# An attention and expert layer on one core: modulation's products on column groups, Q's weights first, beta's turn and two exponentials in other places

## The chip, the cores and the metric

The kernel runs on one core of a Trainium2 chip. The metric is the device time of one execution in microseconds. Before the change three runs gave 2202.17, 2202.97 and 2204.27; the median is 2202.97. One more execution was recorded by the profiler.

## The reference

A block with adaptive layer norm: a modulation vector per batch element shifts, scales and gates an attention layer and a layer of experts. 16 batch elements of 256 tokens of 256 channels, all float32.

```python
mod = (_silu(c) @ wmod).reshape(B, 6, 1, -1)          # c: 16 x 256, wmod: 256 x 1536
sa, ca, ga, sb, cb, gb = ...                           # six parts of 256
ga = (2 * (ga >= 0) - 1) * max(abs(ga), 0.25)          # gb the same
h = _layernorm(x) * (1 + ca) + sa
x = x + ga * attn(h)      # 16 heads of 128; q, k, v, gate projections; chunks of 64 with a decay mask;
                          # beta = softplus(h @ b_w.T + b_b) scales v; q and k are normalised
h = _layernorm(x) * (1 + cb) + sb
x = x + gb * ffn(h)       # routing: softmax, top 6 of 16 experts, weights summed to one; plus a shared expert
```

## The kernel before

Tokens come in eight supertiles of 512 (four tiles of 128). The first phase is the attention: N = 128 steps n, four tiles to one of 32 pairs (head group of four heads, supertile). In a step PE (TensorE) projects Q, K and V of a tile, scores and attends with the tile before, turns Q and K (transposes), and in the second tile of four projects the gate, in the third the output. Weights are split into a rounded high part and the rest (hi and lo), so one projection is six matmuls of 512 columns. ACT (ScalarE) makes squares, copies of turned Q and K, hi parts and the gate's silu; DVE (VectorE) adds the biases (`add_bias`), masks, makes lo parts and the guard of the norms; POOL (GpSimd) raises to powers and scales. The second phase is the experts; the change does not touch it.

Each engine runs its own list in the order in which the code writes it; they meet at semaphores alone. Side work is put into the steps by `plan()`: each step has two places, `side[n, 0]` (between Q's and K's projection on PE) and `side[n, 1]` (at the step's end). Every engine does its part of a task at that place in its own order, tasks of a place in the order in which they were put there. The tasks that matter here:

- `stats`, `norm`, `turn`, `split`: the layer norm of a coming supertile; `turn` on ACT is the scaling by the modulation (two operations for each half), `split` makes its hi part on ACT and its lo part on DVE.
- `beta`: eight small matmuls on column groups and ACT's copy to `small`; `zturn`: PE turns `small`, DVE adds the bias; then the softplus: `exp` (ACT, a table load), `one` (DVE), `log` (ACT, a table load, and another that brings silu's table back), `soft` and `sum` (DVE).
- `lturn`, `prob`, `pick`, `weigh`, `wturn`: the routing; `prob` is ACT's exponential with the same two table loads.
- `prep` and `tile`: weights of later head groups and of the experts, transposed on PE, copied by ACT (hi), subtracted by DVE (lo), stored by DMA. `plan()` puts them into every place that `free` (L106) allows, in order.

The modulation is made in two products. The first (`mod_product(0, ...)`, L755) needs the first third of wmod and comes before anything else on PE; the second (L934) comes at the end of step 1. wmod is the stationary operand there and the turned silu(c), 16 columns, the moving one. Head group 0's weights are transposed in the beginning by `boot_chunk` into the PSUM banks of `boot_ps` (L210); `boot_part` copies them on ACT and DVE. O's two halves go at the end of step 1, and the second product waits for DVE's part of the first half (L933), whose bank it takes. SP issues the transfers in the order of its own list.

```python
                    pe.wait_ge(boot_lo, 9)
                    mod_product(1, s_ps, late_wmod)
```

Of the kernel before, what the change touches and what calls it, by code (L numbers as in the profile page):

```python
# [7 lines left out]
ACT = mybir.ActivationFunctionType  # L8
AX = mybir.AxisListType

P = 128
H = 256
KC = H // P
B = 16
# [53 lines left out]
def plan():  # L68
# [32 lines left out]
    for q in range(NQ - 1):  # L101
        for a in range(2):
            n = 32 * q + 18 + 4 * a
            first_norm(2 * (q + 1) + a, *((n + u, p) for u, p in ((0, 0), (1, 0), (1, 1), (2, 0), (2, 1), (2, 1), (3, 0),
                                                                  (4, 0), (4, 1), (5, 0), (5, 1), (6, 1))))
    free = lambda n, p: (n % TS, p) != (1, 1) and not any(t[0] in CHUNKS or t[:2] == ("split", "f") for t in side[n, p])  # L106
    for g in range(1, NG):
# [25 lines left out]
def build(nc, x, q_w, q_b, k_w, k_b, v_w, v_b, b_w, b_b, og_w, o_w, o_b, gate_w, w13, w2, sw13, sw2, c, wmod, out):  # L133
    ctx = ExitStack()
    with ctx:
# [13 lines left out]

        small_wt, silu_t = sb("small_wt", [P, KC, NH + E]), sb("silu_t", [P, KC, B])  # L150
        small = sb("small", [P, P])
        beta = sb("beta", [P, NT, NH])
# [76 lines left out]
        c_ready, t_ready, t_copied = sem("m_silu"), sem("m_turned"), sem("m_copied")  # L229
        mod_ready, gained = sem("m_mod"), sem("m_gained")  # L230
        boot_turned, boot_hi, boot_lo, boot_stored = sem("boot_turned"), sem("boot_hi"), sem("boot_lo"), sem("boot_stored")
# [84 lines left out]
        def _(sp):  # L316
# [132 lines left out]
            wmod_p = wmod.rearrange("(c p) n -> p c n", p=P)  # L449
            for h in range(KC):  # L450
                sp.dma_start(raw[Q][h][:, :], wmod_p[:, h, 0:512]).then_inc(wmod_loaded[0], 16)
            boot_nat = [nat[0][:, :], nat[1][:, :], gate[:, 0:2, :].rearrange("p a n -> p (a n)"),
                        gate[:, 2:4, :].rearrange("p a n -> p (a n)"), acc[:, 0, :]]
            for kind in range(5):
                sp.dma_start(boot_nat[kind].rearrange("p (h n) -> p h n", h=KC if kind == O else HG), natural(kind, 0))\
                  .then_inc(boot_loaded[kind], 16)
                if kind == V:
# [166 lines left out]
        def _(pe):  # L624
# [32 lines left out]
            def do(task):  # L657
# [18 lines left out]
                elif kind == "zturn" or kind == "lturn":  # L676
                    misc = chunk(task)
                    pe.wait_ge(small_copied, small_at[small_of(task)] + 1)
                    if task == ("zturn", 0):
                        pe.wait_ge(boot_lo, 5)  # L680
                    pe.transpose(misc[:, 0:P], small[:, :], ident).then_inc(side_filled, 1)
                elif kind == "x1":
# [72 lines left out]
            mod_product(0, proj_ps[1], [raw[Q]])  # L755
            boot_nat = [nat[0][:, :], nat[1][:, :], gate[:, 0:2, :].rearrange("p a n -> p (a n)"),
# [12 lines left out]

            for h in range(KC):  # L770
                do(("turn", "a", 0, h))
            for kind in (Q, K):
                for h in range(KC):
                    boot_chunk(kind, h)
            boot_chunk(V, 0)
# [132 lines left out]
            for n in range(N + 2):  # L908
# [20 lines left out]
                if n < 2:  # L929
                    for h in range(KC):  # L930
# [31 lines left out]
        def _(act):  # L962
# [4 lines left out]
            def do(task):  # L967
# [34 lines left out]
                elif kind == "beta" or kind == "logits":  # L1002
                    j = small_at[task]
                    act.wait_ge(side_filled, chunk_at[task] + 1)
                    if j:
                        act.wait_ge(side_filled, chunk_at[turn_of(small_order[j - 1])] + 1)
                    act.activation(small[:, :], misc[:, 0:P], ACT.Copy).then_inc(small_copied, 1)
                    act.wait_ge(small_copied, j + 1)
# [42 lines left out]
            def boot_part(kind, h):  # L1051
# [3 lines left out]
                act.activation(to, boot_ps[j][:, :], ACT.Copy).then_inc(boot_hi, 1)  # L1055

            do(("turn", "a", 0, 0))
            do(("turn", "a", 0, 1))
            boot_part(Q, 0)
            do(("split", "a", 0))  # L1060
            boot_part(Q, 1)
            boot_part(K, 0)
# [53 lines left out]
            for n in range(N + 2):  # L1116
                i, t = divmod(n, TS)
                if n < N:
                    for task in side[n, 0]:
                        do(task)  # L1120
                    square(n, Q)
                    square(n, K)
                if n >= N:
                    silu(n - N)
                if n == N + 1:
                    hi_hidden(0)
                if 1 <= n <= N:
                    copy_turned(n)
                if n >= 2:
                    hi_part(n - 1)  # L1130
                if n < 2:
                    for h in range(KC):
                        boot_part((G, O)[n], h)
# [23 lines left out]
        def _(dve):  # L1157
# [154 lines left out]
            n = KC * B  # L1312
            dve.tensor_copy(silu_t[:, :, :].rearrange("p c b -> p (c b)"), proj_ps[0][:, 0:n])
            for j in range(2):
# [4 lines left out]
            do(("norm", "a", 0))  # L1319
            dve.wait_ge(mod_ready, 1)  # L1320
            dve.tensor_copy(mod[:, 0:4, :].rearrange("p w b -> p (w b)"), proj_ps[1][:, 0:4 * B]).then_inc(gained, 1)
            dve.wait_ge(gained, 1)
# [8 lines left out]

            boot_part(Q, 0)
            do(("split", "a", 0))
            boot_part(Q, 1)
            boot_part(K, 0)
# [4 lines left out]
            def late_modulation():  # L1340
                dve.wait_ge(mod_ready, 2)
                dve.tensor_copy(mod[:, 4:12, :].rearrange("p w b -> p (w b)"), s_ps[:, 0:8 * B]).then_inc(gained, 1)
                dve.wait_ge(made, 3)
# [186 lines left out]
```

## Time and profile before

| what | value |
|---|---|
| median of three runs | 2202.97 us |
| profiled execution | 2203.88 us, span 2202.2 us |
| PE busy | 2158.2 us, 98% of the span |
| ACT, DVE, POOL busy | 47%, 54%, 24% |
| chain that ended last | PE 89%, ACT 4%, DVE 3%, issue 2%, DMA 1% |
| granted clock, mean | 0.996 |

The share of PE says where time is: whatever is on PE's list adds to the span, and work of ACT, DVE, POOL and DMA costs only where PE waits for it. So the waits of PE are the first thing to read, then the chain behind each. The granted clock is that of PE: 1.00 is 2.4 GHz, 0.50 is 1.2 GHz.

### The profile page before, as it was taken

What the parts mean: (1) busy time and instruction counts of PE and PEld (TensorE: products, weight loads), DVE (VectorE), ACT (ScalarE), POOL (GpSimd) and SP (SyncE); (2) the same over time, 40 slices, a digit from 0 to 9 for tenths busy, and PEclk for the clock granted to TensorE, in tenths of its full rate; (3) what the DMA queues carried; (4) which work ended last, traced back from release to release, by engine and by line L of the source; (5) the groups of instructions that cost most, each with busy time, mean ns of one, the idle gap of its engine ahead of it and who ended that gap; (6) DMA issues with size and microseconds to landing.
All of it is one profiled execution on the core that took longest, in us unless ns stands there. A gap on an engine that the chain in (4) does not pass through costs nothing.

```text
span 2202.2 us, 34112 instructions
## 1 busy us (share of the span) xinstructions
PE 2158.2 (98%) x11436; PEld 1816.8 (83%) x11436; DVE 1181.5 (54%) x2171; ACT 1032.5 (47%) x3300; POOL 536.7 (24%) x540
## 2 busy tenths in 40 slices
PE   7999999999999999999999999999999999999999
PEld 6888888888888888888788887888888888888887
DVE  4555555565556455556555454555555555545554
ACT  4645565565565555555556453333433333333332
POOL 2434444344344343334334442000000000000000
PEclk9999999999999999999999999999999999999999
DMA  8464353354453553542432130343334233333221
GB/s 258 143 241 153 125 163 110 100 153 102 124 143 93 163 161 76 151 128 88 156 123 95 56 135 1 139 172 111 116 110 162 92 120 135 119 101 116 90 101 63
DMA packets 191884, 274.66 MB, mean 125 GB/s; under 512 B 99184, under 2 KB 132960, under 8 KB 191712
## 3 DMA queue, kind: packets, MB, share of 16 engines
q1 hardware_dynamic: 191712, 272.49, 38.9%
q8 instruction: 93, 1.52, 0.3%
q14 instruction: 79, 0.65, 0.1%
HBM read 214.79 MB, written 57.67 MB: 124 GB/s over the span
## 4 chain that ended last, share of the span: by engine, by line
PE 89%; ACT 4%; DVE 3%; issue 2%; DMA 1%; SPq 0%; DVEq 0%; ACTq 0%
PE proj_ps L645 46%; PE out_ps L645 14%; PE av_ps L859 5%; PE s_ps L848 4%; PE s_ps L904 3%; PE av_ps L904 3%; PE kt_ps L904 3%; PE qt_ps L904 3%; PE qt_ps L832 2%; PE kt_ps L837 2%; ACT squares L1080 1%; ACT L965 1%; DMA head_scr<-stage 1%; DVE gated L1392 1%; PE misc_ps L664 0%
## 5 line engine op out<-in xcount | busy, mean ns | idle before, releaser
L645 PE MATMUL proj_ps<-w_qkv,h_t 128*128 128x512 f32 x2304 | 614.0, 404 | 16.8 <-DVE q_sb L1371 8.4
L645 PEld LDWEIGHTS proj_ps<-w_qkv,h_t 128*128 128x128 f32 x2304 | 409.0, 189 | 101.9 <-issue 18.2
L645 PE MATMUL proj_ps<-h_t,w_qkv 128*128 128x512 f32 x1800 | 444.1, 391 | 0.1
L645 PEld LDWEIGHTS proj_ps<-h_t,w_qkv 128*128 128x128 f32 x1800 | 335.7, 188 | 69.5 <-issue 0.7
L602 POOL TENSOR_TENSOR inv_norm<-guarded,minus_half 128x8 f32<-128x8 f32 x128 | 209.6, 1638 | 671.5 <-DVE guarded L1384 671.5
L1071 ACT ACTIVATE q_t<-qt_ps 128x512 f32<-128x512 f32 x128 | 76.3, 596 | 314.0 <-PE qt_ps L832 313.9
L645 PE MATMUL proj_ps<-h_t,w_gate 128*128 128x512 f32 x768 | 188.0, 398 | 1.5 <-DVE v_sb L1371 0.7
L1080 ACT ACTIVATE squares<-q_sb 128x128 f32<-128x128 f32 x512 | 151.5, 298 | 76.3 <-DVE q_sb L1371 72.3
L1371 DVE TENSOR_TENSOR q_sb<-proj_ps,bias 128x512 f32<-128x512 f32 x128 | 87.9, 687 | 175.8 <-PE proj_ps L645 168.2
L645 PEld LDWEIGHTS proj_ps<-h_t,w_gate 128*128 128x128 f32 x768 | 141.7, 189 | 35.4 <-ACT gate L1094 4.1
L1080 ACT ACTIVATE squares<-k_sb 128x128 f32<-128x128 f32 x512 | 151.5, 297 | 21.9 <-DVE k_sb L1371 20.1
L1371 DVE TENSOR_TENSOR v_sb<-proj_ps,bias 128x512 f32<-128x512 f32 x128 | 88.5, 691 | 136.6 <-PE av_ps L859 136.4
L645 PE MATMUL out_ps<-gated_hi,w_out 128*128 128x512 f32 x512 | 157.9, 390 | 0.0
L645 PE MATMUL out_ps<-h_t,w_qkv 128*128 128x512 f32 x600 | 152.6, 390 | 0.8 <-DVE acc L1412 0.8
L614 POOL TENSOR_TENSOR v_sb<-v_sb,v_scale 128x512 f32<-128x512 f32 x128 | 138.3, 1080 | 44.8 <-DVE v_sb L1371 36.8
L859 PEld LDWEIGHTS av_ps<-scores,v_sb 128*128 128x128 f32 x1024 | 133.1, 192 | 17.8 <-DVE scores L1377 9.0
L848 PEld LDWEIGHTS s_ps<-q_t,k_t 128*128 128x128 f32 x1024 | 133.8, 191 | 11.3 <-ACT q_t L1071 1.0
L1114 ACT ACTIVATE w_gate<-squares 128x512 fp32r<-128x512 f32 x100 | 63.2, 632 | 163.2 <-DVE squares L1442 159.0
L859 PE MATMUL av_ps<-scores,v_sb 128*128 128x128 f32 x1024 | 137.3, 277 | 1.6 <-DVE scores L1377 0.4
L1114 ACT ACTIVATE w_gate<-v_sb 128x512 fp32r<-128x512 f32 x100 | 63.2, 632 | 155.5 <-DVE v_sb L1442 155.5
L605 POOL TENSOR_TENSOR q_sb<-q_sb,inv_norm 128x512 f32<-128x512 f32 x128 | 133.5, 1043 | 10.0
L848 PE MATMUL s_ps<-q_t,k_t 128*128 128x128 f32 x1024 | 134.7, 274 | 0.8 <-ACT q_t L1071 0.8
(207 smaller groups left out, 3263.8 us busy)
## 6 DMA issues: line engine op xcount, KB each, us to landing
w_qkv<-tile_scr SPq DMA_DIRECT2D x100, 768.0 KB, 4.2
w_qkv<-head_scr SPq DMA_DIRECT2D x45, 1024.0 KB, 11.5
head_scr<-stage SPq DMA_DIRECT2D x30, 512.0 KB, 3.5
w_gate<-head_scr SPq DMA_DIRECT2D x15, 1024.0 KB, 5.0
w_out<-head_scr SPq DMA_DIRECT2D x15, 1024.0 KB, 5.7
tile_scr<-stage SPq DMA_DIRECT2D x25, 512.0 KB, 3.1
x_in<-_attn_hidden_states_dram SPq DMA_DIRECT2D x16, 512.0 KB, 7.5
h_scr<-stage SPq DMA_DIRECT2D x16, 512.0 KB, 3.0
```

The lines of the kernel that those rows point to most:

```text
L602: pool.tensor_tensor(inv_norm[b][:, :], guarded[b][:, :], minus_half[:, :], ALU.pow).then_inc(inverted, 1)
L605: pool.tensor_tensor(q, q, inv_norm[b][:, 0:HG].unsqueeze(2).broadcast_to([P, HG, P]), ALU.mult)\
L614: pool.tensor_tensor(v, v, v_scale[b][:, :].unsqueeze(2).broadcast_to([P, HG, P]), ALU.mult)\
L645: mm = pe.matmul(out, w, y, start=(j == 0 and m == 0), stop=(3 * j + m == n - 1))
L832: mm = pe.transpose(qt_ps[:, h * P:(h + 1) * P], raw[Q][b][:, h * P:(h + 1) * P], ident)
L848: mm = pe.matmul(s_ps[:, at], k_t[:, at], q_t[:, at], start=True, stop=True)
L859: mm = pe.matmul(av_ps[:, at], raw[V][(n - 1) % 2][:, at], scores[:, at], start=True, stop=True)
L904: mm = pe.matmul(y_ps[a][h][:, :], tiles_w[:, w % 4, r, at], y, start=(m == 0 and j == 0), stop=(m == NM - 1 and j == 2))
L1071: act.activation(q_t[:, :], qt_ps[:, :], ACT.Copy).then_inc(qt_copied, 1)
L1080: m = act.activation(squares[:, what, at], raw[what][n % 2][:, at], ACT.Square, accum_out=sumsq[n % 2][:, what * HG + h:what * HG + h + 1])
L1114: act.activation(hid_hi[u % 2], hid[u % 2], ACT.Copy).then_inc(hid_hi_done, 1)
L1371: dve.tensor_tensor(raw[what][t % 2][:, :], proj_ps[at][:, :], bias[:, (i // 2) % 2, what, :], ALU.add)\
```

## The change

Four edits.

1. `mod_product` swaps its operands: the turned silu(c), doubled to 32 columns, is stationary, wmod is the moving one in pieces of 128 columns, and four such pieces go to four column groups of PE (PSUM partitions 0, 32, 64, 96). The product then lies the other way round: ACT copies it to `small`, PE turns it back (`mod_turn`), DVE copies it to `mod`. Three semaphore steps take the place of one.
2. In the beginning Q's weights are loaded and transposed ahead of the first product; ACT and DVE treat both halves of Q earlier.
3. At the end of step 1 the order is: O's first half (now in bank `av_ps`), the product, O's second half (same bank), the turn of the product.
4. In `plan()`, for supertiles 2 to 7, `zturn` comes two places later (a whole step), `exp`, `one`, `log`, `soft` one place later; and `free` no longer lets a `tile` or `prep` into a place that holds `prob`, so all tiles behind it move on.

```diff
-            first_norm(2 * (q + 1) + a, *((n + u, p) for u, p in ((0, 0), ... (2, 1), (2, 1), (3, 0),
-                                                                  (4, 0), (4, 1), (5, 0), (5, 1), (6, 1))))
-    free = lambda n, p: (n % TS, p) != (1, 1) and not any(t[0] in CHUNKS or t[:2] == ("split", "f") ...
+            first_norm(2 * (q + 1) + a, *((n + u, p) for u, p in ((0, 0), ... (2, 1), (2, 1), (4, 0),
+                                                                  (4, 1), (5, 0), (5, 1), (6, 0), (6, 1))))
+    free = lambda n, p: (n % TS, p) != (1, 1) and not any(t[0] in CHUNKS + ("prob",) or t[:2] == ...
...
-        boot_ps = [qt_ps, kt_ps, s_ps, av_ps, out_ps, qt_ps, s_ps, av_ps, s_ps, av_ps]
-        boot_before = [0, 0, 0, 0, 0, 1, 3, 4, 7, 8]
+        boot_ps = [qt_ps, kt_ps, s_ps, av_ps, out_ps, qt_ps, s_ps, av_ps, av_ps, av_ps]
+        boot_before = [0, 0, 0, 0, 0, 1, 3, 4, 8, 9]
...
             def mod_product(j, ps, pieces):
+
                 pe.wait_ge(wmod_loaded[j], 32 * (1 + j))
-                n = 4 * len(pieces)
-                for w in range(n):
+                for i, piece in enumerate(pieces):
                     for h in range(KC):
-                        mm = pe.matmul(ps[:, w * B:(w + 1) * B], pieces[w // 4][h][:, (w % 4) * P:(w % 4 + 1) * P],
-                                       silu_t[:, h, :], start=(h == 0), stop=(h == KC - 1))
+                        for r in range(4):
+                            mm = pe.matmul(ps[r * 2 * B:(r + 1) * 2 * B, i * P:(i + 1) * P],
+                                           silu_t[:, h, :, :].rearrange("p a b -> p (a b)"),
+                                           piece[h][:, r * P:(r + 1) * P], start=(h == 0), stop=(h == KC - 1))
                 mm.then_inc(mod_ready, 1)

+            def mod_turn(j, ps, n):
+                pe.wait_ge(mod_copied, j + 1)
+                for i in range(n):
+                    mm = pe.transpose(ps[:, i * P:(i + 1) * P], small[:, i, :], ident)
+                mm.then_inc(mod_turned, 1)
...
             for h in range(KC):
+                boot_chunk(Q, h)
+            mod_product(0, proj_ps[1], [raw[Q]])
+            mod_turn(0, proj_ps[0], 1)
+            for h in range(KC):
                 do(("turn", "a", 0, h))
...
-                    for h in range(KC):
-                        boot_chunk((G, O)[n], h)
+                    boot_chunk((G, O)[n], 0)
                 if n == 1:
-                    pe.wait_ge(boot_lo, 9)
-                    mod_product(1, s_ps, late_wmod)
+                    pe.wait_ge(boot_lo, 7)
+                    mod_product(1, s_ps[:, 0:2 * P], late_wmod)
+                if n < 2:
+                    boot_chunk((G, O)[n], 1)
+                if n == 1:
+                    mod_turn(1, s_ps[:, 2 * P:4 * P], 2)
...
+            def copy_mod(j, ps, n):
+                act.wait_ge(mod_ready, j + 1)
+                if j:
+                    act.wait_ge(side_filled, chunk_at["zturn", 0] + 1)
+                act.activation(small[:, 0:n, :].rearrange("p a n -> p (a n)"), ps[:, 0:n * P], ACT.Copy)\
+                   .then_inc(mod_copied, 1)
```

PE at the end of step 1, before: the two halves of O (`acc` turned), the product (L751), a weight's transposes, the gate.

```order
L832 MATMUL qt_ps<-ident,q_sb 128x128 x4
L837 MATMUL kt_ps<-ident,k_sb 128x128 x4
L767 MATMUL s_ps<-ident,acc 128x128 x4
L767 MATMUL av_ps<-ident,acc 128x128 x4
L751 MATMUL s_ps<-silu_t,work 128x16 x8
L751 MATMUL s_ps<-silu_t,acc 128x16 x8
L705 MATMUL misc_ps<-ident,nat 128x128 x4
L645 MATMUL proj_ps<-h_t,w_gate 128x512 x24
```

And now (L753 is the product, L761 its turn):

```order
L843 MATMUL qt_ps<-ident,q_sb 128x128 x4
L848 MATMUL kt_ps<-ident,k_sb 128x128 x4
L775 MATMUL av_ps<-ident,acc 128x128 x4
L753 MATMUL s_ps<-work,silu_t 32x128 x8
L753 MATMUL s_ps<-acc,silu_t 32x128 x8
L775 MATMUL av_ps<-ident,acc 128x128 x4
L761 MATMUL s_ps<-ident,small 128x128 x2
L706 MATMUL misc_ps<-ident,nat 128x128 x4
L646 MATMUL proj_ps<-h_t,w_gate 128x512 x24
```

The product moved between the two halves of O, and a turn stands ahead of the weight's transposes.

ACT from the end of step 21 to step 25, before: the squares of step 22 stand ahead of this; `stage` is a weight's copy, L1015 the logarithm with the table load ahead of it and silu's table behind it, L986 the scaling of the next supertile, L995 its split.

```order
L1088 ACTIVATE gated_hi<-gated 128x4x128
L1044 ACTIVATE stage<-misc_ps 128x512
L1015 ACT_TABLE_LOAD
L1015 ACTIVATE soft<-soft 128x64
L965 ACT_TABLE_LOAD
L965 ACTIVATE primed<-minus_half 128x1
L1044 ACTIVATE stage<-out_ps 128x512
...
L1088 ACTIVATE gated_hi<-gated 128x4x128
L986 ACTIVATE h_f<-misc_ps,mod 128x256 x2
L986 ACTIVATE h_f<-out_ps,mod 128x256 x2
```

And now (L1028 is the softplus' exponential, L1031 the logarithm, L1000 the scaling, L1060 a weight's copy):

```order
L1112 ACTIVATE gated_hi<-gated 128x4x128
L1028 ACT_TABLE_LOAD
L1028 ACTIVATE soft<-soft 128x64
L1060 ACTIVATE stage<-misc_ps 128x512
L1060 ACTIVATE stage<-out_ps 128x512
...
L1112 ACTIVATE gated_hi<-gated 128x4x128
L1031 ACT_TABLE_LOAD
L1031 ACTIVATE soft<-soft 128x64
L979 ACT_TABLE_LOAD
L979 ACTIVATE primed<-minus_half 128x1
L1000 ACTIVATE h_f<-misc_ps,mod 128x256 x2
L1000 ACTIVATE h_f<-out_ps,mod 128x256 x2
```

The exponential now stands between a hi part and a weight's copy, and the logarithm moved from the front of step 23 to its end, ahead of the scaling.

ACT at the end of step 44 (routing's exponential L1032, silu's table L965), before and, behind it, now (L1048, L979):

```order
L1088 ACTIVATE gated_hi<-gated 128x4x128
L1032 ACT_TABLE_LOAD
L1032 ACTIVATE prob_ext<-prob_ext 128x4x16
L965 ACT_TABLE_LOAD
L965 ACTIVATE primed<-minus_half 128x1
L1044 ACTIVATE stage<-misc_ps 128x512
L1044 ACTIVATE stage<-out_ps 128x256
L1080 ACTIVATE squares,sumsq<-q_sb 128x128 x4
```

```order
L1112 ACTIVATE gated_hi<-gated 128x4x128
L1048 ACT_TABLE_LOAD
L1048 ACTIVATE prob_ext<-prob_ext 128x4x16
L979 ACT_TABLE_LOAD
L979 ACTIVATE primed<-minus_half 128x1
L1060 ACTIVATE stage<-out_ps 128x256
L1104 ACTIVATE squares,sumsq<-q_sb 128x128 x4
```

The copy of the tile that shared the place with the exponential went to a later step.

## Rows read from the trace of the kernel before

**Rows 1.** Waits of PE over the whole span: who waited for whom, total, times, longest

```profile
PE proj_ps L645 <- DVE q_sb L1371: 8.4, 6, 2.1
...
PE s_ps L751 <- DVE w_out L1330: 3.4, 1, 3.4
...
PE out_ps L681 <- ACT small L1007: 3.2, 6, 0.9
...
PE out_ps L705 <- DMA nat<-in_L_attn_q_w_dram: 0.2, 1, 0.2
```

**Rows 2.** Chain that ended last, first 62 us: start, us, what

```profile
7.93 3.57 PE proj_ps L751 x16
...
17.77 2.40 DVE w_qkv L1330 x4
...
34.75 6.54 PE s_ps L751 x32
```

**Rows 3.** PE's timeline, beginning: start, us, instruction, count, idle before

```profile
13.07 1.06 PE L767 MATMUL qt_ps<-ident,nat 128*128 128x128 f32 x4
...
15.24 0.60 PE L767 MATMUL av_ps<-ident,nat 128*128 128x128 f32 x4
...
42.53 7.13 PE L645 MATMUL proj_ps<-h_t,w_gate 128*128 128x512 f32 x24 [0.30 <-PE misc_ps L705]
```

**Rows 4.** PE's timeline: a beta product, and a gate at full clock

```profile
59.15 0.65 PE L673 MATMUL out_ps<-h_f,small_wt 128*32 128x128 f32 x16 [0.43 <-ACT h_f L986]
...
254.44 5.71 PE L645 MATMUL proj_ps<-h_t,w_gate 128*128 128x512 f32 x24
```

**Rows 5.** Busy time by stretch: PE, PEld, DVE, ACT, POOL, PEclk, DMA, GB/s

```profile
31.30:34.70 3.40, 0.02 (x1) 0.00 (x0) 2.79 (x11) 3.16 (x13) 2.79 (x3) 1.00 1.03 290
35.30:45.50 10.20, 9.90 (x40) 8.95 (x40) 3.76 (x17) 0.64 (x2) 1.82 (x3) 0.50 0.32 85
...
502.90:506.30 3.40, 3.40 (x16) 2.93 (x15) 2.98 (x20) 1.51 (x11) 0.00 (x0) 0.50 0.22 85
```

**Rows 6.** Timelines of ACT and PE at steps 44 and 45

```profile
496.71 1.28 ACT L1032 ACT_TABLE_LOAD   x1
...
499.69 0.58 ACT L1044 ACTIVATE stage<-misc_ps 128x512 fp32r<-128x512 f32 x1
...
501.95 2.13 PE L645 MATMUL proj_ps<-w_qkv,h_t 128*128 128x512 f32 x6 [2.08 <-DVE q_sb L1371]
```

**Rows 7.** PE's timeline at steps 13, 37 and 109

```profile
166.92 1.65 PE L645 MATMUL proj_ps<-w_qkv,h_t 128*128 128x512 f32 x6 [0.83 <-DVE q_sb L1371]
...
415.94 1.67 PE L645 MATMUL proj_ps<-w_qkv,h_t 128*128 128x512 f32 x6 [1.26 <-DVE q_sb L1371]
...
421.40 4.77 PE L645 MATMUL proj_ps<-h_t,w_gate 128*128 128x512 f32 x18 [0.26 <-DVE v_sb L1371]
...
1170.53 1.62 PE L645 MATMUL proj_ps<-w_qkv,h_t 128*128 128x512 f32 x6
...
1173.67 6.15 PE L645 MATMUL proj_ps<-h_t,w_gate 128*128 128x512 f32 x24
```

**Rows 8.** ACT's timeline: the logarithm at step 23

```profile
275.14 1.28 ACT L1015 ACT_TABLE_LOAD   x1
...
278.11 0.58 ACT L1044 ACTIVATE stage<-out_ps 128x512 fp32r<-128x512 f32 x1
```

**Rows 9.** Timelines of DVE and PE at step 23

```profile
276.06 0.69 DVE L1371 TENSOR_TENSOR q_sb<-proj_ps,bias 128x512 f32<-128x512 f32 x1 [0.21 <-DVE stage L1293]
...
277.54 1.62 PE L645 MATMUL proj_ps<-w_qkv,h_t 128*128 128x512 f32 x6
```

**Rows 10.** Timelines of ACT, DVE and PE, steps 23 to 25

```profile
282.54 0.63 ACT L1088 ACTIVATE gated_hi<-gated 128x512 fp32r<-128x512 f32 x1 [0.55 <-DVE gated L1392]
...
287.95 0.17 DVE L1384 TENSOR_SCALAR guarded<-sumsq 128x8 f32<-128x8 f32 x1 [1.75 <-ACT squares L1080]
...
293.15 0.68 DVE L1371 TENSOR_TENSOR q_sb<-proj_ps,bias 128x512 f32<-128x512 f32 x1
...
293.88 1.66 PE L645 MATMUL proj_ps<-w_qkv,h_t 128*128 128x512 f32 x6
```

More of the change, by code:

```diff
@@ L103, in plan @@
             n = 32 * q + 18 + 4 * a
-            first_norm(2 * (q + 1) + a, *((n + u, p) for u, p in ((0, 0), (1, 0), (1, 1), (2, 0), (2, 1), (2, 1), (3, 0),
-                                                                  (4, 0), (4, 1), (5, 0), (5, 1), (6, 1))))
-    free = lambda n, p: (n % TS, p) != (1, 1) and not any(t[0] in CHUNKS or t[:2] == ("split", "f") for t in side[n, p])
+            first_norm(2 * (q + 1) + a, *((n + u, p) for u, p in ((0, 0), (1, 0), (1, 1), (2, 0), (2, 1), (2, 1), (4, 0),
+                                                                  (4, 1), (5, 0), (5, 1), (6, 0), (6, 1))))
+    free = lambda n, p: (n % TS, p) != (1, 1) and not any(t[0] in CHUNKS + ("prob",) or t[:2] == ("split", "f") for t in side[n, p])
     for g in range(1, NG):
@@ L148, in build @@
         b_b_sb = sb("b_b_sb", [P, NH])
-        small_wt, silu_t = sb("small_wt", [P, KC, NH + E]), sb("silu_t", [P, KC, B])
-        small = sb("small", [P, P])
+        small_wt, silu_t = sb("small_wt", [P, KC, NH + E]), sb("silu_t", [P, KC, 2, B])
+        small = sb("small", [P, 2, P])
         beta = sb("beta", [P, NT, NH])
@@ L229, in build @@
         c_ready, t_ready, t_copied = sem("m_silu"), sem("m_turned"), sem("m_copied")
-        mod_ready, gained = sem("m_mod"), sem("m_gained")
+        mod_ready, mod_copied, mod_turned, gained = sem("m_mod"), sem("m_mod_copied"), sem("m_mod_turned"), sem("m_gained")
         boot_turned, boot_hi, boot_lo, boot_stored = sem("boot_turned"), sem("boot_hi"), sem("boot_lo"), sem("boot_stored")
@@ L456, in _ @@
                   .then_inc(boot_loaded[kind], 16)
+                if kind == Q:
+                    for h in range(KC):
+                        sp.dma_start(raw[Q][h][:, :], wmod_p[:, h, 0:512]).then_inc(wmod_loaded[0], 16)
                 if kind == V:
@@ L680, in do @@
                         pe.wait_ge(boot_lo, 5)
-                    pe.transpose(misc[:, 0:P], small[:, :], ident).then_inc(side_filled, 1)
+                    pe.transpose(misc[:, 0:P], small[:, 0, :], ident).then_inc(side_filled, 1)
                 elif kind == "x1":
@@ L770, in _ @@
             for h in range(KC):
+                boot_chunk(Q, h)
+            mod_product(0, proj_ps[1], [raw[Q]])
+            mod_turn(0, proj_ps[0], 1)
+            for h in range(KC):
                 do(("turn", "a", 0, h))
-            for kind in (Q, K):
-                for h in range(KC):
-                    boot_chunk(kind, h)
+            for h in range(KC):
+                boot_chunk(K, h)
             boot_chunk(V, 0)
@@ L929, in _ @@
                 if n < 2:
-                    for h in range(KC):
-                        boot_chunk((G, O)[n], h)
+                    boot_chunk((G, O)[n], 0)
                 if n == 1:
-                    pe.wait_ge(boot_lo, 9)
-                    mod_product(1, s_ps, late_wmod)
+                    pe.wait_ge(boot_lo, 7)
[4 more added lines that the diff above has]
+                    mod_turn(1, s_ps[:, 2 * P:4 * P], 2)
                 if n < N:
@@ L1006, in do @@
                         act.wait_ge(side_filled, chunk_at[turn_of(small_order[j - 1])] + 1)
-                    act.activation(small[:, :], misc[:, 0:P], ACT.Copy).then_inc(small_copied, 1)
+                    if j < 2:
+                        act.wait_ge(mod_turned, j + 1)
+                    act.activation(small[:, 0, :], misc[:, 0:P], ACT.Copy).then_inc(small_copied, 1)
                     act.wait_ge(small_copied, j + 1)
@@ L1055, in boot_part @@
                 act.activation(to, boot_ps[j][:, :], ACT.Copy).then_inc(boot_hi, 1)
+            def copy_mod(j, ps, n):
[4 more added lines that the diff above has]
+                   .then_inc(mod_copied, 1)
+            boot_part(Q, 0)
+            boot_part(Q, 1)
+            copy_mod(0, proj_ps[1], 1)
             do(("turn", "a", 0, 0))
             do(("turn", "a", 0, 1))
-            boot_part(Q, 0)
             do(("split", "a", 0))
-            boot_part(Q, 1)
             boot_part(K, 0)
@@ L1131, in _ @@
                 if n < 2:
-                    for h in range(KC):
-                        boot_part((G, O)[n], h)
+                    boot_part((G, O)[n], 0)
+                if n == 1:
+                    copy_mod(1, s_ps, 2)
+                if n < 2:
+                    boot_part((G, O)[n], 1)
                 if n < N:
@@ L1312, in _ @@
             n = KC * B
-            dve.tensor_copy(silu_t[:, :, :].rearrange("p c b -> p (c b)"), proj_ps[0][:, 0:n])
+            for d in range(2):
+                dve.tensor_copy(silu_t[:, :, d, :], proj_ps[0][:, 0:n].rearrange("p (c b) -> p c b", c=KC))
             for j in range(2):
@@ L1319, in _ @@
             do(("norm", "a", 0))
-            dve.wait_ge(mod_ready, 1)
-            dve.tensor_copy(mod[:, 0:4, :].rearrange("p w b -> p (w b)"), proj_ps[1][:, 0:4 * B]).then_inc(gained, 1)
+            dve.wait_ge(mod_turned, 1)
+            dve.tensor_copy(mod[:, 0:4, :], proj_ps[0][:, 0:P].rearrange("p (r d b) -> p r d b", r=4, d=2)[:, :, 0, :])\
+               .then_inc(gained, 1)
             dve.wait_ge(gained, 1)
@@ L1332, in _ @@
             boot_part(Q, 0)
+            boot_part(Q, 1)
             do(("split", "a", 0))
-            boot_part(Q, 1)
             boot_part(K, 0)
@@ L1340, in late_modulation @@
             def late_modulation():
-                dve.wait_ge(mod_ready, 2)
-                dve.tensor_copy(mod[:, 4:12, :].rearrange("p w b -> p (w b)"), s_ps[:, 0:8 * B]).then_inc(gained, 1)
+                dve.wait_ge(mod_turned, 2)
+                dve.tensor_copy(mod[:, 4:12, :], s_ps[:, 2 * P:4 * P].rearrange("p (r d b) -> p r d b", r=8, d=2)[:, :, 0, :])\
+                   .then_inc(gained, 1)
                 dve.wait_ge(made, 3)
```

2 lines of the change are left out of this document (removed).

## The prediction

> **What bounds the kernel.** I read the waits of TensorE (PE) over the whole span first. PE is busy for 98% of it, so only what PE waits for, what it does twice as slowly, or what it need not do can shorten the run. The list is short: 8.4 us for Q's bias in six waits, 3.4 us once for a DVE part of the output weights, 3.2 us for beta's small copy in six waits [rows 1]. Then I read the chain of waits of the beginning, PE's timeline around it, and the granted clock. Modulation's second product stands on that chain with 6.54 us, behind the 3.4 us wait [rows 1, 2]. PE did nothing from 31.3 to 34.7, and after that the clock was 0.50 (1.2 GHz instead of 2.4) for 10.2 us; a wait of 2.08 us at 500 was followed by 3.4 us at 0.50 [rows 5, 6]. Last I read, step by step, ACT and DVE where the tables of tasks differ: around steps n = 22 to 25, 36 and 44.
>
> **The sum** is made against the profiled execution, 2203.88 us (span 2202.2 and 1.7 around it), which lies 0.9 above the median of the three runs, 2202.97.
>
> **1. Late modulation (n = 1): 8.2 gained, or 6.5.** Before, PE waits for the DVE part of O's first half (3.4 us) and only then starts 16 matmuls of 16 columns; the gate's first matmul starts at 42.53, 7.8 us after the product began at 34.75 [rows 2, 3]. Now the product no longer waits for that part: O's first half went to the other bank, so it runs inside the old wait. Its 16 matmuls of 128 columns on four column groups have the shape of beta's eight, which take 0.65 us [rows 4]; two of those are 1.3, and 3.4 are free. Ends: 0, and at most 3.1 of loss if they took the 6.54 of the old product; I take 0, being nearest to beta's row. The wait itself stays, but what is late next is short: O's second half, two transposes of the copied product, the weight transposes with their drain. In groups of four at 0.60 [rows 3], less overlap, that is 1.4 us, so the gate starts 1.4 instead of 7.8 after the wait: 6.4. What queues behind the new wait of PE for ACT's copy is these transposes and the gate. The copy (256 columns, between half and all of a 512-column one of 0.6) stands on ACT behind the copy that releases the DVE part, so it is done before PE is through O's second half; cost 0, at worst 1. DVE's modulation steps stay beside the gate. The gate's 24 matmuls took 7.13 us here and 5.71 at the full clock [rows 3, 4]: 1.4 more. The shorter wait is still about 2.4 us, more than the one at 500 that cost the clock. I put such a fall at 6 in 10; it costs half of 3.4 us, 1.7.
>
> **2. The first product: 0.4 gained (0 to 0.7).** Q's weights come first, their eight transposes fill the time in which the modulation's weights still land, and the product shrinks from 3.57 us [rows 2] to about 1.3 at the low clock. Against that stand a new round trip (copy on ACT, transpose on PE, copy on DVE, about 1 us) and a transfer that lands later by one of its size. ACT's first scaling comes some 0.4 later, yet a copy of Q on ACT and one DVE part (0.6, a fourth of 2.40 [rows 2]) leave the chain behind it. In step 1 PE waits 0.2 us for a weight transfer whose place in the queue stays [rows 1]; that wait grows and swallows part. I take the middle. With term 1: 8.6 without the fall, 7.2 after 1.0 for it and 0.4 for the unshown round trips.
>
> The Trainium skill (TensorE: Matmul & The Clock Gate, Part 4: PE-mode transpose) says that transposes are not counted as PE work by the clock gate, so they would not lift the clock. That would speak against this order, which puts transposes into the place of products. Here a group of four took 1.06 us at 13.07 and 0.60 at 15.24 with only transposes on PE since 11.4 [rows 3], so in this kernel they do lift it. By the rule the clock would rise only with Q's projection, whose six matmuls (1.62 us in [rows 7]) would take twice that; it is rival E.
>
> **3. The routing's exponential without a weight tile: 12.8 gained.** ACT runs it as two table loads and two small operations, 2.98 us from 496.71 to 499.69, and only then copies the tile's transposes; DVE's part of the tile waits for that, Q's bias waits behind it on DVE, and PE waits 2.08 us for Q's bias [rows 6]. Of the six waits of [rows 1] five are of this kind: 8.4 less the 0.83 at 166.92 [rows 7] is 7.6. Each has followers: from the late matmul at 415.94 to the second gate group at 421.40 pass 5.46 us, in the undisturbed step 3.14 from 1170.53 to 1173.67 and 1.4 for a gate group, 4.5 [rows 7]; so 0.9 more at three places and half of it at two, 3.6. The fall of the clock at 502.9 adds half of 3.4 us [rows 5], 1.6 after overlap. 7.6 + 3.6 + 1.6 = 12.8. The control is in the trace: the sixth exponential has no tile beside it, and PE runs through that step without a wait [rows 7]. The tiles' transposes are not saved; they go to later steps.
>
> **4. Beta's turn one step later: 0.9 gained of 3.2.** PE's wait for beta's copy goes. But the V projection behind it starts at 293.88, and Q's bias, which it needs, starts at 293.15 and takes 0.68 [rows 10]: the wait moves there. What is gained is that a weight transpose instead of the turn fills the idle time; 6 x 0.15. Ends: 0 and 3.2.
>
> **5. The softplus exponential now in a second half-step with a tile: 4.3 lost.** It costs one of the two table loads, so half of 2.98, 1.5 us, ahead of the tile's copy, with the same queue behind it as in 3. In step 23 Q's bias starts at 276.06 (0.68 long) and PE wants it at 277.54 [rows 9]: 0.8 of slack. 1.5 - 0.8 = 0.7 late, and the mask behind it 0.4: 1.1 at the three places with 512 columns (n = 22, 58, 86); copies of 256 columns are some 0.5 shorter, so 0.5 at n = 54 and 90. At n = 26 no tile stands there. Ends: 0 and 5 x 1.5.
>
> **6. The logarithm half a step later: 8.9 lost.** Two loads and two small operations again, 2.97 us from 275.14 to 278.11 [rows 8]. Before, they stood at the beginning of step 23 and hid in squares that had slack. At n = 23, 55 and 87 they now stand ahead of the two scalings of the next supertile. The chain from there has no slack: ACT's hi part at 282.54, scalings, squares, DVE's guard (which waited 1.75 us for these squares), V's bias, the gate product, ACT's hi part and split, DVE's split, Q's bias at 293.15, PE at 293.88 [rows 10]. PE started 0.05 us after Q's bias ended, so 2.97 us on ACT are 2.97 on PE: 3 x 2.97. For the other three logarithms no scaling follows: 0. Ends: 0 and 8.9; I take the upper, as every link is a row.
>
> **7. The clock after the new waits: 3.0 lost.** At those three places PE now stands for about 2.8 us in front of V's projection. That is longer than the 2.08 us that cost the clock; 7 in 10 times 1.4 (1.7 less what a waiting PE would not have used) times 3. Ends: 0 and 3 x 5.1, half of the 10.2 us of [rows 5].
>
> Sum: 7.2 + 12.8 + 0.9 = 20.9 gained, 4.3 + 8.9 + 3.0 = 16.2 lost, net 4.7: 2203.88 - 4.7 = **2199.2 us**. Less than 0.2% (4.4 us) against the median cannot be told from no change.
>
> **Rivals.**
> A, the forecast: 2199.2, its own range 2195 to 2204 (terms 1 and 7 by luck of the clock, 5 by its slack).
> B, the logarithm is absorbed: ACT has idle time in these steps that the rows do not add up, as it had when 2.97 us stood at the beginning of step 23 without a wait of PE. Then 8.9 and 3.0 do not arise: 2187.3. Against it: the guard's 1.75 us of waiting for ACT [rows 10].
> C, slower: after the waits of 7 the clock stays at 0.50 for as long as in the beginning, 10.2 us, so 5.1 instead of 1.0 at each place: 12.3 more, 2211.5. It decides the sign once it happens at two of the three places. For it: the stretch at 35.3. Against it: after the wait at 500 it was 3.4 us [rows 5].
> D, the change does not do what it says at the routing: ACT's squares, late by the same 2.98 us, hold up guard and V's bias, and PE waits there instead. Then 10 of the 12.8 are gone: 2209. Against it: the sixth exponential [rows 7].
> E, the skill's rule on transposes: 1.6 more, 2200.8.
>
> **How the numbers follow.** A 0.60, B 0.19, C 0.08, D 0.08, E 0.05. Of A about four tenths lie below 2198.6 (0.2% under the median): 0.24 + 0.19 = 0.43 faster. C and most of D lie above 2207.4: 0.15 slower. The rest, 0.42, is within 0.2%. For 8 in 10 the range leaves out C and the far part of B: 2187 to 2209.
>
> **What would show it.** Right: the late product starts near 31 and takes about 1.3 us, the gate starts near 35.7; no wait for Q's bias in steps 37, 45, 69, 77 and 101; new waits of some 0.8 us in step 23 and of some 2.8 us before V's projection in steps 25, 57 and 89, put down to Q's bias. Wrong: no wait in those steps (B), a clock of 0.50 for many us behind them (C), or PE waiting for V's bias in steps 37 and 45 (D).

## The result: 2199.8 us, 0.22% faster

The changed kernel takes 2199.81 us (median of 18 runs, 2197.65 to 2202.72), the kernel before 2205.15 us (18 runs, 2202.17 to 2207.21). The ratio is 0.9978, with a 95% interval from 0.9971 to 0.9985. The forecast was 2199.2 us and a little under five microseconds gained; 5.3 were.

The two profiled executions show less of it: their spans are 2202.2 and 2201.0 us. That of the changed kernel is the slowest of its 18 runs (2202.72), that of the kernel before (2203.88) lies under its median. So places are read from these traces, and sizes from the medians.

First the waits of PE over the whole span of the changed kernel: who waited for whom, total, times, longest, as in [rows 1].

```profile
PE proj_ps L646 <- DVE q_sb L1401: 10.4, 8, 2.5
...
PE qt_ps L775 <- DMA nat<-in_L_attn_q_w_dram: 3.7, 1, 3.7
PE av_ps L775 <- DVE w_out L1359: 3.1, 1, 3.1
PE proj_ps L646 <- DVE v_sb L1401: 2.3, 4, 0.8
PE out_ps L706 <- DMA nat<-in_L_attn_o_w_dram: 1.9, 1, 1.9
PE out_ps L706 <- DMA nat<-in_L_attn_q_w_dram: 1.7, 1, 1.7
```

The six waits for beta's small copy are gone. Q's bias costs PE more than before (10.4 us for 8.4), but these are other waits. PE's timeline shows where (start, us, instruction, count, idle before): first the beginning, then steps 23 to 25, then V's projection in step 45.

```profile
26.90 0.63 PE L706 MATMUL out_ps<-ident,nat 128*128 128x128 f32 x4 [1.71 <-DMA nat<-in_L_attn_q_w_dram]
...
31.53 0.65 PE L753 MATMUL s_ps<-work,silu_t 128*32 128x128 f32 x16
31.99 0.62 PE L753 MATMUL s_ps<-acc,silu_t 128*32 128x128 f32 x16
35.67 1.12 PE L775 MATMUL av_ps<-ident,acc 128*128 128x128 f32 x4 [3.06 <-DVE w_out L1359]
...
38.37 7.17 PE L646 MATMUL proj_ps<-h_t,w_gate 128*128 128x512 f32 x24 [0.30 <-DVE w_out L1359]
...
276.48 1.65 PE L646 MATMUL proj_ps<-w_qkv,h_t 128*128 128x512 f32 x6 [0.59 <-DVE q_sb L1401]
...
291.23 1.66 PE L646 MATMUL proj_ps<-w_qkv,h_t 128*128 128x512 f32 x6 [0.62 <-DVE v_sb L1401]
...
296.30 1.95 PE L646 MATMUL proj_ps<-w_qkv,h_t 128*128 128x512 f32 x6 [2.52 <-DVE q_sb L1401]
...
498.26 1.62 PE L646 MATMUL proj_ps<-w_qkv,h_t 128*128 128x512 f32 x6
```

The late product starts at 31.53, is through at 32.61 (31.99 and 0.62), and lies inside the wait for O's first half on DVE, as forecast. The gate starts at 38.37, where [rows 3] had 42.53 and the forecast 35.7. The wait of 2.08 us in step 45 [rows 6] is gone. The new waits stand at steps 23 and 25.

The next lines are the chain behind the wait at 296.30, from the timelines of ACT and DVE.

```profile
281.89 0.63 ACT L1112 ACTIVATE gated_hi<-gated 128x512 fp32r<-128x512 f32 x1 [0.89 <-DVE gated L1422]
282.54 1.28 ACT L1031 ACT_TABLE_LOAD   x1
283.83 0.26 ACT L1031 ACTIVATE soft<-soft 128x64 f32<-128x64 f32 x1
284.11 1.28 ACT L979 ACT_TABLE_LOAD   x1
...
285.51 1.00 ACT L1000 ACTIVATE h_f<-misc_ps,mod 128x256 f32<-128x256 f32 x2
...
290.38 0.17 DVE L1414 TENSOR_SCALAR guarded<-sumsq 128x8 f32<-128x8 f32 x1 [4.08 <-ACT squares L1104]
...
295.57 0.68 DVE L1401 TENSOR_TENSOR q_sb<-proj_ps,bias 128x512 f32<-128x512 f32 x1
```

The logarithm now stands between ACT's hi part and the scalings and holds them up by 2.97 us (282.54 to 285.51). DVE's guard waits 4.08 us for the squares, where it waited 1.75 [rows 10]. PE loses 0.62 + 2.52 us.

The Trainium skill (ScalarE: Activation LUTs, What ACT_TABLE_LOAD costs) gives 1283 ns for the load and about 1380 ns for a drain, some 2.66 us for each switch of tables. The load agrees with the 1.28 us here. Two switches and two operations together take 2.97 us here, so this trace has no room for two such drains, and the measured 2.97 decides.

Last the granted clock (columns as in [rows 5]: PE, PEld, DVE, ACT, POOL, PEclk, DMA, GB/s), in the beginning and behind the three long waits.

```profile
35.00:38.00 3.00, 2.33 (x10) 2.00 (x10) 1.16 (x3) 0.60 (x1) 2.84 (x4) 0.50 0.84 152
38.00:41.00 3.00, 2.70 (x7) 2.15 (x7) 2.58 (x14) 0.60 (x1) 0.17 (x1) 0.50 0.51 182
...
296.30:300.00 3.70, 3.70 (x15) 2.95 (x16) 2.51 (x5) 2.46 (x16) 0.86 (x1) 0.67 1.03 415
...
627.40:631.00 3.60, 3.60 (x14) 2.85 (x15) 2.22 (x5) 2.43 (x16) 0.83 (x1) 0.67 0.30 116
...
964.80:968.00 3.20, 3.06 (x18) 2.45 (x19) 2.65 (x6) 2.45 (x16) 0.37 (x1) 1.00 1.01 413
```

The clock fell behind two of the three waits of 2.5 us, and came back within a few microseconds each time.

To see where time was won and lost I subtracted, step by step, the start of Q's turn in the changed kernel from its start before. This gives the lead of the changed kernel at each step:

| step | lead, us | what lies before it, from the row above |
|---|---|---|
| 2 | 4.1 | the beginning |
| 13 | 1.5 | longer waits for o_w and q_w, at 104.57, 113.84 and 160.71 |
| 23 | 0.6 | exponential at n = 22 |
| 25 | -3.3 | logarithm at n = 23 |
| 37, 45 | 0.1, 5.0 | routing's exponentials without a tile |
| 55, 57, 59 | 3.9, -0.1, -2.2 | exponential, logarithm, exponential |
| 69, 77 | 0.9, 3.3 | routing |
| 87, 89, 91 | 2.0, -0.5, -1.6 | exponential, logarithm, exponential |
| 101 | 0.8 | routing |
| 110 | 1.3 | nothing of note, up to the end of the span (1.2) |

### The profile page after: what moved, and what is told of

The parts are those of the page before. It is cut to its first block, busy times and chain, and to the rows that moved or that the text cites. A ratio compares the mean times of both kernels' runs of the same rounds, so it can differ in the third digit from the quotient of the medians.

```text
span 2201.0 us, 34123 instructions
## 1 busy us (share of the span) xinstructions
PE 2153.0 (98%) x11439; PEld 1812.9 (82%) x11439; DVE 1179.0 (54%) x2172; ACT 1033.1 (47%) x3302; POOL 535.7 (24%) x540
## 4 chain that ended last, share of the span: by engine, by line
PE 89%; DVE 4%; ACT 3%; issue 2%; DMA 2%; SPq 1%; DVEq 0%; ACTq 0%
PE proj_ps L646 47%; PE out_ps L646 14%; PE av_ps L870 5%; PE s_ps L859 4%; PE s_ps L915 3%; PE av_ps L915 3%; PE kt_ps L915 3%; PE qt_ps L915 3%; PE qt_ps L843 2%; PE kt_ps L848 2%; DMA nat<-in_L_attn_q_w_dram 1%; DMA head_scr<-stage 1%; ACT squares L1104 0%; DVE gated L1422 0%; PE misc_ps L665 0%
## 5 line engine op out<-in xcount | busy, mean ns | idle before, releaser
L646 PE MATMUL proj_ps<-w_qkv,h_t 128*128 128x512 f32 x2304 | 614.2, 405 | 20.0 <-DVE q_sb L1401 10.4
```

The lines of the kernel that those rows point to most:

```text
L646: mm = pe.matmul(out, w, y, start=(j == 0 and m == 0), stop=(3 * j + m == n - 1))
```

## The experiments

Two theories stood after the result. T1: the beginning carries the whole gain, and what the plan gains at the routing it loses at the softplus. T2: the 2.6 us lost again in steps 8 to 13 belong to the change, so the beginning is worth 1.5 us and the plan the rest. Two kernels tell them apart, and two more undo one term each.

**The plan alone.** The kernel before with `first_norm`'s new places and the new `free`.

> The kernel before with part 4 of the change alone (places of beta's turn and of the softplus, no weight tile beside the routing's exponential). Theory T1: what the plan gains (routing, beta's turn: about 18 us) and what it loses (exponential and logarithm of the softplus: about 18.7 us, both by comparing the starts of the same step in the two profiles) cancel, so 2205 us, the same as before, and the whole 5.3 us of the change lie in the beginning. Rival T2: of the beginning only 1.5 us are left, since PE waits longer for weight transfers at steps 8 to 13; then the plan carries the other 3.8 us and this kernel takes 2201.4.

Measured 2206.25 us (ratio 1.0005, 0.9996 to 1.0014): no gain. T1.

**The beginning alone.** The changed kernel with the old places and the old `free`.

> The changed kernel with the old plan, so parts 1 to 3 alone. T1: 2200 us, all of the 5.3 us. T2: 2203.6 us (4.1 us ahead at step 2, 2.6 of them lost again at steps 8 to 13 in waits for o_w and q_w). My sum on record had 7.2 us for these parts, which would be 2198.

Measured 2198.73 us (0.9972, 0.9961 to 0.9984), 6.3 us under the kernel before. T1 again, and T2 falls: in this trace the lead at step 13 is 4.9 us, after 5.3 at step 2. Between these steps the changed kernel's trace lost 2.6 us; none of the eight other traces with an edited beginning loses more than 0.8, and that of the plan alone, which leaves the beginning as it was, loses 1.3. So the 2.6 us belong to that execution. Two rows of the waits of PE with the beginning alone:

```profile
PE proj_ps L646 <- DVE q_sb L1401: 8.2, 6, 1.8
...
PE out_ps L682 <- ACT small L1023: 3.5, 6, 0.9
```

The two groups of waits of [rows 1] are all there, untouched by the beginning.

**Beginning and routing.** The softplus back in its old places; the routing's exponential stays without a tile.

```diff
-first_norm(... (2, 1), (2, 1), (4, 0), (4, 1), (5, 0), (5, 1), (6, 0), (6, 1))
+first_norm(... (2, 1), (2, 1), (3, 0), (4, 0), (4, 1), (5, 0), (5, 1), (6, 1))
```

> The changed kernel with beta's turn and the softplus back in their old places; the routing's exponential stays without a tile. Theory: the losses at steps 22 to 25, 54 to 59 and 86 to 91 go (8.4 for the exponential, 10.3 for the logarithm, clock falls within) and 2 us of beta's waits come back: 2199.8 - 16.7 = 2183 us. By the terms on record it would be 2199.8 - 4.3 - 8.9 - 3.0 + 0.9 = 2184.5. Rival: ACT and DVE are short of time in these steps either way, and PE's wait only shows elsewhere: 2195 or more.

Measured 2185.94 us (0.9912, 0.9898 to 0.9925). Its waits of PE:

```profile
PE out_ps L682 <- ACT small L1023: 3.1, 6, 0.9
...
PE proj_ps L646 <- DVE q_sb L1401: 0.8, 1, 0.8
```

Of the six waits for Q's bias one is left, at step 13, the 0.83 us of [rows 7]; beta's six are back. Against the beginning alone the routing is worth 12.8 us (2198.7 less 2185.9). The rival, that the waits only go elsewhere, falls.

The tiles that had to leave the exponential's places come at the end here: PE's timeline has their transposes in steps 105 to 111, three of them in these rows.

```profile
1108.43 0.60 PE L718 MATMUL out_ps<-ident,nat 128*128 128x128 f32 x4
...
1162.18 0.60 PE L718 MATMUL misc_ps<-ident,nat 128*128 128x128 f32 x4
...
1180.73 0.38 PE L718 MATMUL misc_ps<-ident,nat 128*128 128x128 f32 x2
```

**The logarithm alone moved on.** It goes to n = 25, 57, 89 and 29, 61, 93, ahead of no scaling. In what follows u counts the steps from the one in which the layer norm of a coming supertile begins (n = 18 + u, 22 + u and so on).

```diff
-first_norm(... (4, 0), (4, 1), (5, 0), (5, 1), (6, 0), (6, 1))
+first_norm(... (4, 0), (4, 1), (5, 0), (7, 0), (7, 1), (8, 0))
```

> The changed kernel with the logarithm alone moved on, from the end of a supertile's sixth step (u = 5, second half) to the first half of u = 7, soft and sum behind it; it then stands at n = 25, 57, 89 and 29, 61, 93, where no scaling follows. Theory: the 2.5 us waits before V's projection at steps 25, 57 and 89 and their clock falls go, those of the exponential stay: 2199.8 - 10.3 = 2189.5 us (by the terms on record 2199.8 - 8.9 - 3.0 = 2188). Rival: the 2.97 us of the logarithm are late for something at n = 25, 57, 89 as well (a weight's copy stands there), and it stays near 2198.

Measured 2187.84 us (0.9920, 0.9906 to 0.9933): 12.0 us off the changed kernel. The 2.5 us waits are gone; of the eight that are left, none over 0.83, five are the exponential's. First the row of the waits of PE:

```profile
PE proj_ps L646 <- DVE q_sb L1401: 4.1, 8, 0.8
```

And V's projection of step 25 in PE's timeline, without a wait:

```profile
288.74 1.63 PE L646 MATMUL proj_ps<-w_qkv,h_t 128*128 128x512 f32 x6
```

**The exponential moved on as well**, from the second half of u = 4 to the first half of u = 5:

```diff
-first_norm(... (4, 0), (4, 1), (5, 0), (7, 0), (7, 1), (8, 0))
+first_norm(... (4, 0), (5, 0), (5, 1), (7, 0), (7, 1), (8, 0))
```

> The changed kernel with the logarithm at the first half of u = 7 (as in the kernel with the later logarithm, 2187.8 us) and also the softplus' exponential half a step later, from the end of u = 4 to the first half of u = 5, one behind it. Theory: the waits of 0.3 to 0.8 us before K's projection (Q's bias) and before V's (V's bias) at steps 22 to 23, 54 to 55, 58 to 59, 86 to 87, 90 to 91 go, 8.4 us by the starts of the steps: 2179.4 us; by the term on record, 4.3, 2183.5. This is the version that ought to beat both kernels. Rival: at the first half of a step the table load is as much in the way of the weight's copy that stands there: 2187.8.

Measured 2181.68 us (0.9893, 0.9878 to 0.9908): 6.2 us more. Among its waits of PE none is for Q's bias and none for beta's copy. The exponential stands ahead of a weight's copy here too (n = 23), and PE does not wait behind it; the rival falls.

**Beta's turn alone.** The old places, with the turn half a step later, `(3, 1)` for `(3, 0)`. The change itself moves it by a whole step, to `(4, 0)`. Either way the place `(3, 0)` becomes free, and `plan()` puts a weight's task there as long as any is left:

> The kernel with the routing and the beginning changed but the softplus in its old places (2185.9 us), with beta's turn alone moved, by half a step (from the first to the second half of u = 3), so that PE no longer meets ACT's copy of beta at once. Theory: the six waits for that copy, 3.1 us in the trace, go without another wait in their place, and the exponential stays in its old place: 2182.8 us. By the term on record, where the wait moves to the bias of V or Q, 0.9 of it is gained: 2185.0. Rival: the turn comes so late that the exponential waits for it on ACT and holds up what follows: 2186 or more.

Measured 2183.92 us (0.9900, 0.9885 to 0.9915), 2.0 us under the kernel that it was made from by the medians, 2.6 by the ratios. The intervals overlap, so the times alone do not rule out zero. In its waits of PE beta's copy is absent, and part of it has come back at Q's bias in front of V's projection, at three of the six places. These are the rows of PE's timeline:

```profile
288.29 1.66 PE L646 MATMUL proj_ps<-w_qkv,h_t 128*128 128x512 f32 x6 [0.85 <-DVE q_sb L1401]
...
615.07 1.65 PE L646 MATMUL proj_ps<-w_qkv,h_t 128*128 128x512 f32 x6 [0.53 <-DVE q_sb L1401]
...
945.48 1.66 PE L646 MATMUL proj_ps<-w_qkv,h_t 128*128 128x512 f32 x6 [0.31 <-DVE q_sb L1401]
```

That is 1.7 of the 3.1 us. Where the rest shows, the starts of the steps tell: from step 21 to 104 this kernel gains nothing on the one that it was made from (0.0), and from 104 to 113 it gains 2.5 us. The places freed at u = 3 take weights' tasks earlier, and the transposes of steps 105 to 111 shown above are gone (the last one starts at 1104.78, in step 104). So what these traces show as gained is room for the moved tiles, not the wait.

**The beginning taken apart.** First the order of loads and of the first product as before, on column groups all the same.

> The changed kernel with part 2 undone: the first third of wmod is loaded ahead of Q's weights, the first product (still on column groups, still turned back) stands ahead of Q's transposes, the scalings ahead of Q's copies. On record is 0.4 us of gain for part 2, so 2200.2 us here. Theory from the traces: part 2 gained 0.5 us up to Q's projection (17.98 for 18.51) and lost 0.7 to 1.0 behind it, since the next group's q_w is asked for later by SP (17.03 for 16.28) and PE waits 1.7 us for it; undone, that wait falls under 0.8, everything from the late product to the gate comes 0.7 us earlier, and the time is 2199.1. Rival: the transfer lands late in any order, since the 16 engines are full until then; the wait stays above 1.4 us and the time is 2200.3 or more.

Measured 2201.11 us (0.9981, 0.9972 to 0.9990). That is the rival's time, and it cannot be told from the changed kernel's 0.9978. PE's timeline:

```profile
10.95 1.11 PE L664 MATMUL misc_ps<-ident,xn 128*128 128x128 f32 x4 [1.56 <-DVE xn L1210]
...
15.16 0.60 PE L774 MATMUL av_ps<-ident,nat 128*128 128x128 f32 x4
...
19.76 1.63 PE L645 MATMUL proj_ps<-w_qkv,h_t 128*128 128x512 f32 x6 [1.10 <-DVE w_qkv L1357]
...
27.13 0.63 PE L705 MATMUL out_ps<-ident,nat 128*128 128x128 f32 x4 [0.22 <-DMA nat<-in_L_attn_q_w_dram]
...
38.68 7.33 PE L645 MATMUL proj_ps<-h_t,w_gate 128*128 128x512 f32 x24 [0.30 <-DVE w_out L1357]
```

Neither reading was right in full. The wait for q_w fell to 0.22 us, as the theory said; but not since the transfer came earlier (26.90 there, 27.13 here): PE came later, with waits for DVE in their place. So Q's weights first do bring Q's projection forward, from 19.76 to 17.98, and the next group's q_w gives it back.

Then the late product behind both halves of O, as before the change:

```diff
-boot_chunk(O, 0); wait boot_lo >= 7; mod_product(1, ...); boot_chunk(O, 1); mod_turn(1, ...)
+boot_chunk(O, 0); boot_chunk(O, 1); wait boot_lo >= 9; mod_product(1, ...); mod_turn(1, ...)
```

> The changed kernel with part 3 undone: at the end of step 1 both halves of O's transposes come first, the product behind the wait for the first half's DVE part, its turn behind it; the shape of the product stays as changed. Theory: the 1.3 us of the product and about 0.9 us of its round trip through ACT come out from under the wait, O's second half (0.5 us) goes under it: gate 1.7 us later than in the changed kernel, 2201.5 us. So of what parts 1 and 3 gain, some 5 us are the shape and under 2 the order. Rival: the gate waits for O's parts on DVE or the clock's fall decides, and the order is worth nothing: 2199.8; or it is worth most of the gain: 2204 or more.

Measured 2203.04 us (0.9991, 0.9982 to 1.0000), 3.2 us over the changed kernel, in PE's timeline:

```profile
35.60 1.08 PE L753 MATMUL s_ps<-work,silu_t 128*32 128x128 f32 x16 [3.62 <-DVE w_out L1356]
...
38.04 0.69 PE L761 MATMUL s_ps<-ident,small 128*128 128x128 f32 x2 [0.50 <-ACT small L1075]
...
39.88 6.81 PE L646 MATMUL proj_ps<-h_t,w_gate 128*128 128x512 f32 x24 [0.30 <-PE misc_ps L706]
```

The gate comes 1.5 us later (39.88 for 38.37). By the medians about half of the beginning's 6 us is the order. The two intervals make this uncertain by more than 2 us, so the expected 1.7 for the order is not excluded. That the rest is the shape of the products is a subtraction: no kernel here has the old shape in the new order.

Last, with exponential and logarithm later, q_w of the next group issued ahead of the late two thirds of wmod:

> The kernel with exponential and logarithm later (2181.7 us), with one transfer moved: the next group's q_w is issued ahead of the last two thirds of wmod, not behind them and the tokens. Theory: PE's wait for that transfer in step 1 (1.4 us there, 1.7 in the changed kernel) is what took back the earlier start; it goes, late product and gate come 1.4 us earlier, 2180.2 us. Rival 1: the wait for O's first half on DVE grows by as much, 2181.7. Rival 2: the later wmod holds up the late product, over 2183.

Measured 2180.86 us (0.9888, 0.9871 to 0.9904). In PE's timeline the wait for q_w is gone, the wait for O's first half has not grown (2.87 for 3.08, so rival 1 falls), and the gate starts at 37.09 for 38.08 in the kernel that it was made from:

```profile
25.14 0.60 PE L707 MATMUL out_ps<-ident,nat 128*128 128x128 f32 x4
...
27.52 1.66 PE L647 MATMUL proj_ps<-w_qkv,h_t 128*128 128x512 f32 x6 [0.38 <-DVE q_sb L1402]
...
34.37 1.12 PE L776 MATMUL av_ps<-ident,acc 128*128 128x128 f32 x4 [2.87 <-DVE w_out L1360]
...
37.09 7.18 PE L647 MATMUL proj_ps<-h_t,w_gate 128*128 128x512 f32 x24 [0.33 <-DVE w_out L1360]
```

One microsecond at the gate is 0.05%, which these intervals do not show; the trace does. This version and the one with both operations later are 1.1% faster than the kernel before and beat the changed kernel by 18 to 19 us.

## Why the prediction came out, step by step

| step | forecast | measured | from |
|---|---|---|---|
| 1 and 2, the beginning | 7.2 gained | 6.3, 6.4 | the beginning alone against before; changed kernel against the plan alone |
| 3, routing | 12.8 gained | 12.8 | beginning and routing against the beginning |
| 4, beta's turn | 0.9 gained | 4.3 | both later against beginning and routing |
| 5, softplus exponential | 4.3 lost | 6.2 lost | both later against the logarithm later |
| 6 and 7, logarithm and clock | 11.9 lost | 12.0 lost | changed kernel against the logarithm later |

The intervals of the ratios, taken as independent, make each difference uncertain by 2.5 to 4.5 us. The kernels form one chain from before to changed, so the measured terms must add up to the whole, and do: 5.2 gained, where the forecast had 4.7. That this came so close is in part luck. Term 4 was 3.4 too small and term 5 was 1.9 too small, with opposite signs in the sum, and the beginning was 0.9 too large.

Steps 1 and 2 were right in mechanism and a little too large. The parts that term 1 names, 6.4 and 1.4, add up to 7.8 and not to its 8.2; with that the beginning would have been 6.8. The product took 1.1 us, where 1.3 was forecast, inside the old wait. But the wait for O's first half ended at 35.67, 1.4 us later than the forecast had it (1.4 ahead of the gate at 35.7), since PE now waits 1.7 us for the next group's q_w; the prediction had said that this wait would grow and priced it within the 0.4 of step 2, which was too little. And the way from the wait's end to the gate took 2.7 us in the profiled execution (35.67 to 38.37) for the 1.4 of the forecast, at the low clock; without the fall it is 1.6 (35.72 to 37.33 in the trace with the logarithm later).

Step 3 came out as forecast in its mechanism; that it agrees to the decimal is luck. The leads show 15.7 us from step 21 to 104, and 3.2 given back at steps 105 to 112, where the moved tiles' transposes now stand (both from the beginning against beginning and routing). The 1.6 us that the forecast had for the clock's fall are not in this pair: with the beginning alone the wait of step 45 is 1.76 us and the clock behind it stays at 1.00 (496 to 503 us).

Step 4 took the wait to move to Q's bias at every place and credited 0.15 us for each, for a weight's transpose in the idle time. With the turn half a step later the wait moves at three places of six, with 1.7 of 3.1 us. With the turn a whole step later, as in the change, and the other two operations out of the way, it moves nowhere: PE waits neither for beta's copy nor for Q's bias. By the starts of the steps that kernel gains 2.4 us on beginning and routing from step 21 to 104, and 2.5 at steps 105 to 112. This second half the prediction did not have: the freed places take the tiles that would otherwise come at the end. The whole step alone, with exponential and logarithm in their old places, was not run.

Step 5 was mis-sized too. The waits came out as forecast: 0.59 us at step 23 and 0.81 at 59 and 87 (0.7), 0.33 at 55 and 91. What follows them did not: by the leads between the two kernels that differ in the exponential alone, the five places cost 1.0 to 1.5 us each (forecast 1.1 at three and 0.5 at two), and steps 25 and 57 another 0.3 each, 6.9 in all.

Steps 6 and 7: three waits of 2.52 us, each with 0.3 to 0.8 before K's projection ahead of it, together 2.9 to 3.3 us for the 2.97 forecast; the clock fell at two of three for 7 in 10 forecast. By the starts of the steps, against the kernel with the logarithm later, the three places cost 4.4 and 4.4 us where the clock fell and 2.9 where it did not, so a fall cost 1.5 for the 1.4 forecast.

Of the rivals, B (the logarithm is absorbed) falls with these waits; C (clock low for 10 us) with the two stretches of a few microseconds; D (the routing's waits move) with steps 37 and 45; E (transposes do not lift the clock) falls with all the traces of the changed beginning, in which groups of four transposes are down to 0.60 us before Q's projection starts at 17.5 to 18.1. The clearest is the kernel with wmod first: its first product is over by 9.4, PE has nothing but transposes from 10.95 on, and the group at 15.16 takes 0.60 us already. The Trainium skill (TensorE: Matmul & The Clock Gate, Part 4: PE-mode transpose) says that transposes do not count as PE work for the clock in the same way. Trace and rule differ, and the trace decides for this kernel.

## What to carry over

What a pair of table loads on ACT costs depends on the slack of what stands behind it on that engine. Ahead of the next supertile's scalings all of its 2.97 us reached PE, ahead of the copy of a weight tile PE waited 1.3 to 2.1 us, and in its later places, with the exponential moved on too, PE did not wait behind it at all. So before a side task is moved, follow the first instruction behind it on its engine down to the matmul that waits for it: for the logarithm this forecast 11.9 us of loss, and 12.0 were measured. A moved task also frees a place, and what moves into it counts as well: half of what beta's turn gained came from there. And a change that gains 17 and loses 18 in one plan is worth taking apart: with the losing operations moved past the scalings it is worth 1.1% where the whole was worth 0.2%.

## What the runs showed of the hardware

The clock after the wait for O's first half is not the same from run to run of the same instructions. The wait is 3.05 to 3.08 us in the changed kernel and in five kernels that differ from it only later, and the gate's 24 matmuls behind it took 7.17, 6.72, 7.33, 7.23, 6.85 and 5.71 us. In the last the clock did not fall at all, as a row of each stretch shows (first the kernel with the beginning alone, then that with the logarithm later).

```profile
35.00:38.00 3.00, 2.05 (x11) 1.68 (x12) 1.51 (x4) 1.19 (x2) 2.84 (x4) 0.73 0.77 214
```

```profile
35.00:38.00 3.00, 1.98 (x13) 1.69 (x14) 1.55 (x4) 1.20 (x2) 2.84 (x4) 1.00 0.84 221
```

The start of Q's turn in step 2 moves by 2.5 us with it (51.72 and 49.24), half of what the change gains. A single pair of traces could not have settled this change.

The transfer of the next group's q_w, issued at 16.4 to 17.2 us, landed at 26.2 to 27.1 in each trace of the changed kernel's order of loads and in the one with wmod first; issued at 11.5 it was there when PE came for it at 25.14.
